# The head of the 16-head attention one round earlier inside the FP4 net, with all six stack pieces of the first sequence

### What is the reference?

```python
x = x + _L0_attn_ref(_layernorm(x), ...)      # scan
x = x + _L0_ffn_ref(_layernorm(x), ...)       # FP4 net
x = x + _L1_attn_ref(_layernorm(x), ...)      # 16-head attention
x = x + _L1_ffn_ref(_layernorm(x), ...)       # local attention, depth 2

# FP4 net: both operands of each product are quantised in blocks of 16
scale = max(abs(xb)) / 6;  q = grid(xb / scale) * scale
h = silu(gate) * y;  return fp4_linear(h, w_down)

# 16-head attention
q, k, v = split(hidden @ w_attn.T + b_attn)   # 16 heads of 8
w = softmax(causal(q @ k.T / sqrt(8)));  return (w @ v) @ w_proj.T + b_proj
```

### What was edited?

Every step of the head runs one round earlier. SyncE issues all six pieces of sequence 0 inside the net. In the attention phase it issues none for sequence 0; the rows of ones of the second buffer are issued ahead of the first piece of sequence 1, and the wait for them stands ahead of the first row of maxima of sequence 1.

```diff
     def vector(n):
-        if n == 5:
+        if n == 4:
             v.tensor_scalar(VEC[:, 0:1], VEC[:, 0:1], HD1 ** -0.5, None, ALU.mult).then_inc(filled, 1)
             v.tensor_scalar(BV[:], ones, VEC[:, 2:3], None, ALU.mult).then_inc(filled, 1)
             v.memset(KS[0][:], 0.0).then_inc(filled, 1)
-        elif n == 6:
+        elif n == 5:
             v.wait_ge(g["b_out"].sem, g["b_out"].at(0))
             stats(0)
-        elif n == 8:
+        elif n == 7:
             v.wait_ge(set_c, 1)
             v.tensor_copy(CB[:], banks[:, 6, 0:D]).then_inc(filled, 1)
 
     def gpsimd(n):
-        if n == 7:
+        if n == 6:
             deviation(0)
             normalise(0)
-        elif n == 9:
+        elif n == 8:
             split_high(0)
             split_low(0)
 
     def scalar(n):
-        if n == 8:
+        if n == 7:
             a.wait_ge(filled, 1)
             turned(0)
             take_qk(0, 1)
             take_qk(0, 0)
 
     def tensor(n):
-        if n == 7:
+        if n == 6:
             pe.wait_ge(filled, 2)
             pe.matmul(banks[:, 6, 0:D], BV[:], WP[:], start=True, stop=False)
             pe.matmul(banks[:, 6, 0:D], ones[0:1, :], ROW[0:1, D:2 * D], start=False, stop=True).then_inc(set_c, 1)
-        elif n == 8:
+        elif n == 7:
             turn_x(0)
             pe.wait_ge(filled, 4)
             project(0, 1)
...
         sp.wait_ge(filled, 3)
         ones_rows(0)
         sp.wait_ge(set_d, 64)
-        for k in (0, 1, 2):
+        for k in range(2 * PARTS):
             stack(0, k)
...
-            sp.wait_ge(set_v, 2)
-            ones_rows(1)
-            sp.wait_ge(set_d, 128)
-            pipeline(C_SYNC_ORDER, dict(stack=stack, max_row=max_row), B, first=1)
+            def later_stack(i, k):
+                if i == 1 and k == 0:
+                    sp.wait_ge(set_v, 2)
+                    ones_rows(1)
+                if i:
+                    stack(i, k)
+
+            def row_of_max(i, q):
+                if i == 1 and q == 0:
+                    sp.wait_ge(set_d, 128)
+                max_row(i, q)
+
+            pipeline(C_SYNC_ORDER, dict(stack=later_stack, max_row=row_of_max), B, first=1)
```

### Where does the old version spend its time?

The page is one execution under the profiler, slowest core; times in us unless marked ns, Lnnn a source line. Parts: engine busy times, 40 slices in busy tenths (PEclk is TensorE's granted clock), DMA queues, the critical chain, the costliest instruction groups (busy, mean ns, idle before and its releaser), DMA issues. The chain is left out here.

```text
span 1624.6 us, 37396 instructions
## 1 busy us (share of the span) xinstructions
PE 1334.3 (82%) x15421; PEld 920.8 (57%) x15421; DVE 1144.5 (70%) x2702; ACT 906.0 (56%) x1583; POOL 1099.4 (68%) x1116
## 2 busy tenths in 40 slices
PE   2688778456554699999995589999999999999986
PEld 1466566335443356666552366776667666676664
DVE  2888988578973678888751567777777777777753
ACT  2666656234443066777663456666666666666652
POOL 3888887168785356666533777777777777777750
PEclk9889989767787699999997899999999999999998
DMA  3000000000000111111102000000000000000000
GB/s 111 1 1 1 1 1 1 0 0 1 1 1 20 43 41 43 46 46 44 43 3 86 1 5 5 6 5 5 6 5 5 5 4 5 12 12 11 12 12 23
DMA packets 34652, 27.46 MB, mean 17 GB/s; under 512 B 14961, under 2 KB 32562, under 8 KB 34482
## 3 DMA queue, kind: packets, MB, share of 16 engines
q1 hardware_dynamic: 34482, 25.07, 4.9%
HBM read 8.02 MB, written 2.10 MB: 6 GB/s over the span
## 5 line engine op out<-in xcount | busy, mean ns | idle before, releaser
L2217 POOL TENSOR_TENSOR d_ss<-d_ss,mhalf 128x16 f32<-128x16 f32 x64 | 187.6, 2930 | 5.3
L1568 ACT ACTIVATE c_pt<-banks 128x512 f32<-128x512 f32 x256 | 140.0, 607 | 27.3 <-PE banks L1773 25.0
L2222 POOL TENSOR_TENSOR d_qa<-d_qa,d_qb 128x1024 f32<-128x1024 f32 x64 | 150.5, 2361 | 0.0
L2409 PE MATMUL banks<-d_wq,d_ht 128*128 128x512 f32 x256 | 128.2, 626 | 16.6 <-DVE d_qb L2098 9.8
L1669 PE MATMUL banks<-c_ks,c_qs 96*128 96x256 bf16 (+3 forms) x512 | 127.4, 319 | 9.0 <-DMA c_ks<-c_part 5.2
L1632 POOL TENSOR_SCALAR_AFFINE_SELECT c_pt<-c_pt 128x384 f32<-128x384 f32 x128 | 66.7, 521 | 96.3 <-ACT c_pt L1568 96.2
L433 POOL TENSOR_TENSOR a_yh<-a_yh,a_tp 128x511 f32<-128x511 f32 (+2 forms) x96 | 115.9, 1213 | 17.5 <-ACT a_tp L485 12.1
L2228 POOL TENSOR_TENSOR d_qn<-d_qa,d_ss 128x1024 f32<-128x1024 f32 x64 | 121.7, 1902 | 2.6 <-POOL d_qa L2222 0.4
L2294 ACT ACTIVATE d_sq<-banks 128x1024 f32<-128x1024 f32 x64 | 65.6, 1024 | 102.7 <-PE banks L2409 102.7
L2109 DVE TENSOR_REDUCE d_ss<-d_sq 128x16 f32<-128x1024 f32 x64 | 77.6, 1215 | 47.4 <-ACT d_sq L2294 47.4
L1773 PE MATMUL banks<-c_qs,c_ks 100*128 100x256 bf16 (+3 forms) x512 | 101.6, 303 | 8.2 <-DMA c_qs<-c_mhl 5.5
(11 more groups left out here) (296 smaller groups left out, 4227.1 us busy)
## 6 DMA issues: line engine op xcount, KB each, us to landing
c_qs<-c_part SPq DMA_DIRECT2D x96, 64.0 KB
c_ks<-c_part SPq DMA_DIRECT2D x192, 32.0 KB
out<-x SPq DMA_DIRECT2D x8, 256.0 KB, 2.6
d_hs<-y SPq DMA_DIRECT2D x64, 31.8 KB
d_w<-in_d_w SPq DMA_DIRECT2D x2, 857.0 KB, 6.3
d_wq<-in_d_wq SPq DMA_DIRECT2D x2, 832.0 KB, 6.3
c_qs<-c_mhl SPq DMA_DIRECT2D x64, 4.0 KB
d_hs<-y SPq DMA_DIRECT2D x48, 0.2 KB
```

The lines of the kernel that those rows point to most:

```text
L1568: last = a.activation(PT[:, slot, block_at:block_at + 512], banks[:, at, :], ACT.Exp)
L2217: p.tensor_tensor(SS[:, 2, t, :], SS[:, 1, t, :], g["mhalf"][:, 0:2 * H2], ALU.pow)\
L2222: p.tensor_tensor(QA[:, t % 2, :], QA[:, t % 2, :], QB[:, t % 2, :], ALU.add)\
L2409: last = pe.matmul(banks[:, at + c, :], HT[:, t * P:(t + 1) * P], wqkv(i, c))
```

### How fast was the old version?

| what | value |
|---|---|
| median of three runs | 1630.23 us (1625.28 to 1633.12) |
| profiled execution, its own time | 1626.39 us |
| its span in the trace | 1624.6 us |
| granted TensorE clock, mean | 0.922 |
| busy: TensorE, VectorE, GpSimd, ScalarE | 82%, 70%, 68%, 56% of the span |
| last addition of the FP4 net starts | 520.97 us |
| first scores of the attention | 523.17 us |

### Faster or slower?

The edit saved 0.64% of the run time.

Over 14 runs each the changed kernel took a median of 1622.41 us (1614.75 to 1626.92), the kernel before 1632.66 us (1625.28 to 1639.5). The ratio is 0.9936, with a 95% interval from 0.9923 to 0.9949: 10.4 us less, between 8.3 and 12.6. All ratios here leave out the rare slow runs (of the kernel before, one of 25 took 2055.5 us in the session of the first four experiments, and one of 13 took 3138.51 us in that of the last two), so they can differ slightly from the quotient of the medians given. The profiled execution has a span of 1618.5 us, against 1624.6 us before.

A forecast was written before the change was run, and what follows sets the result against it. GpSimd carries most of each last net round; a chain of waits paces the attention's first 30 us, then TensorE binds. Net -2.6, copies -5.2, clock -0.8: -8.6 us, so 1621.6 us, range 1614 to 1628.5.

The forecast's parts named there:

- The split of q and k (four GpSimd instructions, 6.8 us) leaves the last round: End of the net, last round: the last quantisation no longer waits behind the split on GpSimd; -6.8 us.
- The split nearly hides in idle time one round earlier: Round before the last: GpSimd's idle time of 5.92 us nearly swallows the split; net price +0.9 us.
- The projection chain, one round further up: Net, a round that GpSimd fills: of VectorE's 4.27 us tanh wait about 1 us is slack; +3.3 us.
- The normalisation moves without cost: Net, one round up: VectorE's wait of 4.56 us behind it costs there what it cost before.
- The attention: -5.2 us forecast, as TensorE's wait goes and the second sequence's split follows.: Start of the attention: pieces 3 to 5 issued inside the net end TensorE's 5.25 us wait; -5.2 us.
- The clock stays up without the gap: Start of the attention: TensorE keeps its higher clock a while; only -0.8 us, as VectorE's maxima pace much.

The follow-up runs named there:

- the first four experiments: Against the kernel before: only the ones behind, 0.9951; only the head earlier, 0.9979; six pieces in the net, 1.0012; head earlier, split late, ones behind, 0.9957.
- the last two: Changed kernel with pieces 3 to 5 sent in the attention: 1623.91 us against 1631.8 us, ratio 0.9949; the kernel before unchanged, second trace: span 1629.6 us.
- Two kernels of this study whose clock rose earlier: Against the kernel before: all six pieces in the net, head unmoved, 1635.86 us; head earlier but split late, ones behind, 1626.41 us.

### Why was the prediction right, and where a step of it was not?

The forecast was 1621.6 us, 8.6 us less than before; measured were 1622.41 us and 10.4 us less (8.3 to 12.6). That the two times agree within 1 us is partly luck: the forecast started from the 1630.23 us of the first three runs, where the median of fourteen is 1632.66 us, and its gain was 1.8 us too small. The main cause is shown: in the attention phase, the copies that TensorE waited for stood on SyncE's queue behind a wait for a memset, four copies of ones that nobody needed yet, and a wait until these had landed; together they held the first piece back by 10.7 us. With nothing changed but this order (the eighteen copies of stack pieces 3 to 5 first, the rows of ones of the second buffer and the wait for them behind) the kernel took 1624.82 us against 1633.93 us, ratio 0.9951 (0.9932 to 0.9970), TensorE's wait of 5.25 us went, and the attention came 5.4 us earlier. The second part is the net: with only the head moved up one round the kernel took 1630.08 us against the same 1633.93 us, ratio 0.9979 (0.9965 to 0.9993), and the net was 3.3 us shorter.

- *The split of q and k (four GpSimd instructions, 6.8 us) leaves the last round: -6.8 us forecast.* Measured -6.4 us: the last round went from 21.24 to 14.80 us. Most of the split lay on the path. With the rest of the head moved and the split alone held back in the last round, that round took 19.91 us, against 13.78 us with the split moved too: 6.1 us for the split itself.
- *The split nearly hides in idle time one round earlier: +0.9 us forecast.* That round went from 19.84 to 19.64 us, so -0.2 us. The entry was a balance of two things, the split coming in and the projection chain (transposition, projection and reading of q and k) going out. With the split held back, the round before the last took 17.60 us instead of 20.85 us, so the split costs 3.25 us there, less than half its length, and the chain's leaving pays for most or all of it.
- *The projection chain, one round further up: +3.3 us forecast.* That round took 23.70 us, where the two early rounds without any step of the head take 20.63 and 20.56 us: +3.1 us. VectorE's wait for the tanh stayed at 4.28 us, so some 1.2 us of it was slack in this trace.
- *How firm the three sizes are.* In the session in which the head was moved alone, the rounds of the kernels with it unmoved and moved give -7.8 us (21.59 to 13.78), +0.55 us (20.30 to 20.85) and +4.0 us (20.49 to 24.49); the sum, -3.3 us, is nearly that of the three sizes above, -3.5 us. The gain of the net is firm; its division among the rounds is not.
- *The normalisation moves without cost.* It holds: its round took 24.08 us in the old place and 24.09 us in the new one.
- *The attention: -5.2 us forecast, as TensorE's wait goes and the second sequence's split follows.* Measured -5.5 us at the first row-of-maxima product and -5.7 us at the statistics of sequence 3 and of sequence 7, counted from the net's last addition. The size was right, but the prediction put it down to the pieces being issued inside the net. That is the step that failed: without sending them there, only reordered, the attention was within 0.3 us of the changed kernel. Sending all six in the net without moving the head took back what the order gives: 1635.86 us against 1633.93 us before (ratio 1.0012, interval 0.9997 to 1.0027) and against 1624.82 us with the order alone, as the issue of SyncE's 36 copies then held the first scores back to 11.58 us after the net's last addition.
- *The clock stays up without the gap, worth 0.8 us.* It did stay up: from 546.9 to 557.8 us a 256-column product took 0.27 us, before 0.39 us. In this changed kernel TensorE then waited 5.56 us for the first row of maxima instead of 2.80 us, since SyncE issues that copy behind fifteen stack copies of the next sequence, and those wait for the split on GpSimd. So the faster products ended in a longer wait on SyncE's queue; of the term some 0.5 us at most remains (5.7 measured, less the 5.2 of the entry before). Two kernels of this study whose clock rose earlier, before the second sequence's projection was done, did reach their first row-of-maxima product 1.1 us sooner. In its section "What's actually happening" the Trainium skill's page "TensorE: Matmul & The Clock Gate" tells of two states, 1.2 and 2.4 GHz. This trace agrees: the granted clock was 0.50 from 547.7 to 565 us before, where a 256-column product took 0.39 to 0.42 us, and 1.00 from 545.9 to 557.9 us after, where it took 0.27 us.
- *The rest.* Net and attention up to sequence 7 give 3.1 + 5.7 = 8.8 us by the traces, inside the measured interval. The 1.6 us that are left up to its middle value are not placed: the tail of the attention was 4.5 us shorter in the trace after than in the first one of before, but a second trace of the kernel before had a tail of 126.78 us as well, against 126.18 us after, so this is mostly chance. That the tail gains a little on the average of many runs is possible and was not shown.

The Trainium skill's page "DMA: Bandwidth & Descriptors", section "Issuing engines are not separate DMA queues", calls the time to initiate a DMA usually small relative to the DMA itself. In this case it wasn't small, and the measurement decides: SyncE took 24.9 us to issue 36 copies of 32 and 64 KB (496.17 to 521.06 us), 0.69 us each and one after another, while the last pieces before the change were in place some 1.7 us after their issue ended (546.01 to 547.69 us). For the whole row of copies the issue took most of the time.

### What carries over to other kernels?

Read the queue of the engine that issues the copies like that of any other engine: which copies and which waits stand ahead of the copy that the critical engine waits for, and whether anybody needs them yet. Here the order alone gave all that the larger move seemed to give in the attention. Before copies are moved ahead of a meeting of all engines, sum their issue time up to it, since the meeting waits for the last issue. And when work moves between rounds, the price in its new round and the relief from what leaves that round are two entries: book them apart.

### What did the runs show of the hardware?

The same kernel differed by 5.0 us of span between two traces. The net and the attention up to sequence 7 differed by 0.1 us, but the part ahead of the net took 7.0 us more in the second, the local attention 1.9 us more (741.2 and 743.1 us), and a fall of TensorE's granted clock to about a half near the end of the 16-head attention was there in the first trace alone (130.63 against 126.78 us for that stretch). In the 3 us before that fall TensorE had been busy for 1.79 us; in the trace after the change it was busy for 1.25 us in the 3 us from 841 us on, and the granted clock stayed at 1.00.

The rounds of the net had other lengths in the session of the first four experiments than in the others, with nothing changed in them: additions 19.85, 20.49, 24.67 and 22.46 us apart with only the ones moved, where the first trace of the kernel before has 20.63, 20.56, 23.91 and 20.75 us. The net's whole length agreed (205.69 and 205.05 us). The first four experiments ran on another chip than the last two, whose rounds are those of the first traces within 0.1 us; whether the chip or the session makes the difference stays open. So single rounds are compared here only inside one session.
